# Output stores on two queues, a buffer for the second half's first rows, and six residual tiles

## What was changed

- Rows 0 to 15 of the second half are loaded into a buffer of their own, early, with the loads of the first half, and are normalised there after the second sweep of the first half. The first two sweeps of the second half read (and the first one writes) them there; rows 16 and up are in y as before.
- Each group's output store is split by partition half: SyncE issues half 0, ACT half 1. A store of either queue waits for the one two groups before it.
- In the first half POOL adds all eight lower residual groups, in the second groups 1, 3, 5 and 7.
- The residual has six tiles that are used in turn, not eight. Lower groups 6 and 7 are loaded after the stores of groups 0 and 1 are issued.
- Rows of groups 1 to 7 of the next half are loaded one group later: those of group m after the store of group m+1 is issued and the one of group m is done.

```diff
--- before.py
+++ after.py
@@ -813,6 +813,8 @@
 
 def sweeps(nc, sem, x1s, out, taps, gn2_scale, gn2_bias, bank):
 
+    RESBUFS = 6
+    EARLY = 16
...
         fresh = sb("fresh", [P, CHAINS, 2, CB, W2])
-        res = sb("res", [P, OUTS, 2, OUTBLOCKS, HB, SIDEW])
+        res = sb("res", [P, RESBUFS, 2, OUTBLOCKS, HB, SIDEW])
+        early = sb("early", [P, EARLY * LINE])
...
         turned = [sem(f"turned{c}") for c in range(CHAINS)]
-        res_in = [sem(f"res_in{m}") for m in range(OUTS)]
+        res_in = [sem(f"res_in{m}") for m in range(RESBUFS)]
         upper_added = sem("upper_added")
         added = {"dve": sem("added_dve"), "pool": sem("added_pool")}
-        out_done = [sem(f"out_done{q}") for q in range(2)]
+        early_in = [sem(f"early_in{k}") for k in range(EARLY // LOADROWS)]
+        out_done = [[sem(f"out_done{hp}_{q}") for q in range(2)] for hp in range(2)]
...
 
-        POOL_GROUPS = [list(range(1, OUTS))] * (HALVES - 1) + [[2, 5]]
+        POOL_GROUPS = [list(range(OUTS))] * (HALVES - 1) + [[1, 3, 5, 7]]
...
 
+        def res_turn(s, m, side):
+
+            n = s * SIDES * OUTS + (1 - side) * OUTS + m
+            return n % RESBUFS, n // RESBUFS
+
         def group_sum(s, m, side, eng, engine):
 
-            eng.wait_ge(res_in[m], 16 * RESLOADS * (s * SIDES + SIDES - side))
+            r, turn = res_turn(s, m, side)
+            eng.wait_ge(res_in[r], 16 * RESLOADS * (turn + 1))
             for dx in range(2):
                 v = y[:, BLOCK * (1 + m * OUTBLOCKS):BLOCK * (1 + (m + 1) * OUTBLOCKS)]\
                     .rearrange("p (n j a) -> p a n j", j=W2, a=2)[:, dx, :, side * SIDEW:(side + 1) * SIDEW]
-                last = engine.tensor_tensor(v, v, res[:, m, dx].rearrange("p i b j -> p (i b) j"), ALU.add)
+                last = engine.tensor_tensor(v, v, res[:, r, dx].rearrange("p i b j -> p (i b) j"), ALU.add)
             last.then_inc(upper_added if side else added[adder(s, m)[0]], 1)
...
+
+        def stored(s, m):
+            return 16 * PAIRS * ((s * OUTS + m) // 2 + 1)
+
+        def store(eng, s, m, hp):
+            if s > 0 or m >= 2:
+                eng.wait_ge(out_done[hp][m % 2], stored(s, m) - 16 * PAIRS)
+            for p in range(PAIRS):
+                dst = out[2 * p + s].rearrange("c (i a) w -> a c i w", a=2)
+                eng.dma_start(dst[hp, :, m * OUTBLOCKS:(m + 1) * OUTBLOCKS, :],
+                              y[hp * C:(hp + 1) * C, BLOCK:].rearrange("p (i b w) -> p b i w", b=HB, w=W)
+                              [:, p, m * OUTBLOCKS:(m + 1) * OUTBLOCKS, :]).then_inc(out_done[hp][m % 2], 16)
...
             def next_rows(s, k):
-                load_rows(s, k, k % INFLIGHT, 16 * ((s * LOADS + k) // INFLIGHT))
+                load_rows(s, k, k % INFLIGHT, 16 * (LOADS // INFLIGHT + (k - EARLY // LOADROWS) // INFLIGHT)
+                          if k - EARLY // LOADROWS >= INFLIGHT else None)
 
             def load_res(s, m, side):
+                r, turn = res_turn(s, m, side)
+                if turn > 0:
+                    used = s * SIDES * OUTS + (1 - side) * OUTS + m - RESBUFS
+                    us, um = used // (SIDES * OUTS), used % OUTS
+                    if used // OUTS % SIDES == 0:
+                        sp.wait_ge(upper_added, us * OUTS + um + 1)
+                    else:
+                        who, count = adder(us, um)
+                        sp.wait_ge(added[who], count)
                 for hp in range(2):
                     for dx in range(2):
...
+
...
                             load_rows(0, k * INFLIGHT + (INFLIGHT + r), r, k * 16 + 16)
+                    for k in range(EARLY // LOADROWS):
+                        sp.dma_start(early[:, k * LOADROWS * LINE:(k + 1) * LOADROWS * LINE]
+                                     .rearrange("p (h n) -> p h n", n=LINE),
+                                     x1s[:, :, k * LOADROWS:(k + 1) * LOADROWS, 1, :, :]
+                                     .rearrange("a c h b j -> (a c) h (b j)")).then_inc(early_in[k], 16)
+                if s > 0:
+                    sp.wait_ge(upper_added, (s - 1) * OUTS + OUTS)
                 for m in range(OUTS):
                     load_res(s, m, 1)
-                for m in range(OUTS):
-                    sp.wait_ge(upper_added, s * OUTS + m + 1)
+                for m in range(RESBUFS):
                     load_res(s, m, 0)
                 for m in range(OUTS):
                     who, count = adder(s, m)
                     sp.wait_ge(added[who], count)
-                    store(s, m)
-                    if s + 1 < HALVES:
-
-                        sp.wait_ge(out_done[m % 2], 16 * STORES * (m // 2 + 1))
-                        next_rows(s + 1, 2 * m)
-                        next_rows(s + 1, 2 * m + 1)
-            for q in range(2):
-                sp.wait_ge(out_done[q], 16 * STORES * HALVES * OUTS // 2)
+                    store(sp, s, m, 0)
+                    if m + RESBUFS < OUTS:
+                        load_res(s, m + RESBUFS, 0)
+                    if s + 1 < HALVES and m >= 1:
+                        for hp in range(2):
+                            sp.wait_ge(out_done[hp][(m - 1) % 2], stored(s, m - 1))
+                        if m >= 2:
+                            next_rows(s + 1, 2 * (m - 1))
+                            next_rows(s + 1, 2 * (m - 1) + 1)
+                if s + 1 < HALVES:
+                    for hp in range(2):
+                        sp.wait_ge(out_done[hp][(OUTS - 1) % 2], stored(s, OUTS - 1))
+                    next_rows(s + 1, 2 * (OUTS - 1))
+                    next_rows(s + 1, 2 * (OUTS - 1) + 1)
+            for hp in range(2):
+                for m in range(OUTS - 2, OUTS):
+                    sp.wait_ge(out_done[hp][m % 2], stored(HALVES - 1, m))
...
         def _(act):
+            def normalise(s, rows):
+                for b in range(HB):
+                    last = nc.scalar.activation(rows[:, b], rows[:, b], ACT.Identity,
+                                                bias=gn2_bias[:, s, b:b + 1], scale=gn2_scale[:, s, b:b + 1])
+                last.then_inc(rows_ready, LOADROWS)
+
+            def loaded(tensor, start):
+                return tensor[:, bass.ds(start, LOADROWS * LINE)].rearrange("p (h b j) -> p b h j", b=HB, j=W2)
+
...
-                        last.then_inc(rows_ready, LOADROWS)
+                if s == 0:
+                    with act.Fori(0, LOADS // INFLIGHT) as k:
+                        for r in range(INFLIGHT):
+                            act.wait_ge(rows_in[r], k * 16 + 16)
+                            normalise(0, loaded(y, k * (INFLIGHT * LOADROWS * LINE) + r * LOADROWS * LINE))
...
 
+                def next_normalise(k):
+                    n = k - EARLY // LOADROWS
+                    act.wait_ge(rows_in[k % INFLIGHT], 16 * (LOADS // INFLIGHT + n // INFLIGHT + 1))
+                    normalise(s + 1, loaded(y, k * LOADROWS * LINE))
+
+                if s + 1 < HALVES:
+                    for k in range(EARLY // LOADROWS):
+                        act.wait_ge(early_in[k], 16)
+                        normalise(s + 1, loaded(early, k * LOADROWS * LINE))
+                for m in range(OUTS):
+                    who, count = adder(s, m)
+                    act.wait_ge(added[who], count)
+                    store(act, s, m, 1)
+                    if s + 1 < HALVES and m >= 3:
+                        next_normalise(2 * (m - 2))
+                        next_normalise(2 * (m - 2) + 1)
+                if s + 1 < HALVES:
+                    for k in range(2 * (OUTS - 2), LOADS):
+                        next_normalise(k)
...
-                dve.wait_ge(rows_ready, s * H + LOADROWS)
+                dve.wait_ge(rows_ready, s * H + (EARLY if s > 0 else LOADROWS))
                 for c in range(CHAINS):
                     if s > 0:
                         dve.wait_ge(line_ready[c], s * LINES)
-                    nc.vector.tensor_copy(inner(line, c), row(0, c)).then_inc(line_ready[c], 1)
-                with dve.Fori(0, (STEPS - 1) // 2) as it:
-                    dve.wait_ge(rows_ready, it * 2 + (s * H + 3))
+                    nc.vector.tensor_copy(inner(line, c), early_row(0, c) if s > 0 else row(0, c))\
+                        .then_inc(line_ready[c], 1)
+                if s > 0:
+                    with dve.Fori(0, (EARLY - 2) // 2) as it:
+                        for half in range(2):
+                            for c in range(CHAINS):
+                                r = early_row(it * 2 + (1 + half), c)
+                                step(TD, c, half, r, r, it * 2 + (base + 1 + half))
+                    dve.wait_ge(rows_ready, s * H + EARLY + 1)
                     for half in range(2):
                         for c in range(CHAINS):
-                            r = row(it * 2 + (1 + half), c)
-                            step(TD, c, half, r, r, it * 2 + (base + 1 + half))
```

(59 more changed lines are left out.)

## The computation

```python
def _sweep(x, K, pad, reverse):          # along the first spatial axis
    ...
    def step(prev, xi):
        new = xi + jax.nn.relu(_slice_conv(prev, K, pad))
        return (new, new)
    _, rest = lax.scan(step, xs[0], xs[1:])
...
x = x + _L0_conv_ref(_gn(x), ...)
# _L1_conv_ref: the sweeps td, dt (over rows), then lr, rl (over columns), each on the result of the one before
x = x + _L1_conv_ref(_gn(x), L1_conv_kernel_td, L1_conv_kernel_dt, L1_conv_kernel_lr, L1_conv_kernel_rl)
```

## Baseline

| | before |
|---|---|
| time, median of 3 | 3249.05 us |
| span of the profiled execution | 3248.6 us |
| PE busy | 2833.8 us (87%) |
| DVE busy | 1934.5 us (60%) |
| ACT busy | 666.8 us (21%) |
| POOL busy | 509.1 us (16%) |
| residual loads | 512 of 64 KB |
| output stores | 128 of 256 KB |
| row loads of the sweeps | 32 of 1024 KB |

### Its profile

The page is one execution under the profiler, slowest core; times in us unless marked ns, Lnnn a source line. Parts: engine busy times, 40 slices in busy tenths (PEclk is TensorE's granted clock), DMA queues, the critical chain, the costliest instruction groups (busy, mean ns, idle before and its releaser), DMA issues. The chain is left out here.

```text
span 3248.6 us, 59497 instructions
## 1 busy us (share of the span) xinstructions
PE 2833.8 (87%) x21626; PEld 2546.0 (78%) x21626; DVE 1934.5 (60%) x4965; ACT 666.8 (21%) x1502; POOL 509.1 (16%) x315
## 2 busy tenths in 40 slices
PE   5968696554599999999999996999999999999980
PEld 2423282221599999999999996999999999999980
DVE  6657798999544444456666664444444466666661
ACT  1164223222500055520000000310355500000000
POOL 0065146777000000000000224000000000000410
PEclk9988898776799999999999998999999999999995
DMA  6300004777960000000000153861000000000428
GB/s 272 154 16 0 26 1 115 209 207 207 273 96 6 0 0 0 0 0 0 0 0 0 17 87 97 254 137 29 0 0 0 0 0 0 0 0 0 77 34 198
DMA packets 445717, 204.17 MB, mean 63 GB/s; under 512 B 274928, under 2 KB 439024, under 8 KB 439408
## 3 DMA queue, kind: packets, MB, share of 16 engines
q1 hardware_dynamic: 445680, 203.75, 24.3%
HBM read 136.59 MB, written 67.11 MB: 63 GB/s over the span
## 5 line engine op out<-in xcount | busy, mean ns | idle before, releaser
L973 PE MATMUL bank<-line,taps 128*128 128x128 f32 x20320 | 2274.8, 274 | 43.6 <-DVE line L1008 41.9
L973 PEld LDWEIGHTS bank<-line,taps 128*128 128x128 f32 x20320 | 2273.8, 191 | 44.5 <-DVE line L1008 42.4
L996 DVE SCALAR_TENSOR_TENSOR line<-bank,y 128x128 f32<-128x128 f32 x2032 | 676.1, 333 | 1058.0 <-PE bank L973 1054.8
L998 DVE SCALAR_TENSOR_TENSOR y<-bank,y 128x128 f32 (+1 forms) x1520 | 566.4, 373 | 0.0
L857 POOL TENSOR_TENSOR y<-y,res 128x1024 f32<-128x1024 f32 x50 | 124.5, 2530 | 2226.8 <-DVE y L998 2122.1
L953 ACT ACTIVATE y<-fresh 64x128 f32 (+1 forms) x1024 | 325.4, 318 | 654.0 <-DVE fresh L998 648.0
L655 PE MATMUL bank<-z,c 128*128 128x512 f32 x256 | 173.8, 844 | 115.1 <-ACT g L691 112.2
L655 PEld LDWEIGHTS bank<-z,c 128*128 128x128 f32 x256 | 67.3, 274 | 220.8 <-ACT g L691 152.7
L942 ACT ACTIVATE y<-y,gn_bias,gn_scale x128 | 93.7, 802 | 677.7 <-DMA y<-x_rows 676.3
L998 DVE SCALAR_TENSOR_TENSOR fresh<-bank,y 128x128 f32<-128x128 f32 x512 | 143.8, 281 | 0.0
L772 DVE SCALAR_TENSOR_TENSOR x<-fly,xc 128x512 f32<-128x512 f32 x96 | 128.8, 1393 | 12.1 <-POOL fly L719 12.1
(11 more groups left out here) (129 smaller groups left out, 995.7 us busy)
## 6 DMA issues: line engine op xcount, KB each, us to landing
xb<-in_x SPq DMA_DIRECT2D x16, 2048.0 KB, 16.9
xc<-in_x SPq DMA_DIRECT2D x32, 1024.0 KB, 5.8
x_rows<-x SPq DMA_DIRECT2D x64, 512.0 KB, 7.9
y<-x_rows SPq DMA_DIRECT2D x32, 1024.0 KB, 8.1
res<-x_rows SPq DMA_DIRECT2D x512, 64.0 KB, 2.7
out<-y SPq DMA_DIRECT2D x128, 256.0 KB, 4.9
taps<-in_kern SPq DMA_DIRECT2D x1, 1280.0 KB, 5.5
mat<-in_mats SPq DMA_DIRECT2D x1, 384.0 KB, 7.7
```

The lines of the kernel that those rows point to most:

```text
L973: last = nc.tensor.matmul(sums(c, sweep, parity), taps[:, sweep * SHIFTS + d, :], line[:, c, :, d:d + W2], start=(d == 0), stop=(d == SHIF ...
L996: nc.vector.scalar_tensor_tensor(out=inner(line, c), in0=sums(c, sweep, parity), scalar=0.0, in1=src, op0=ALU.max, op1=ALU.add).then_inc(l ...
L998: nc.vector.scalar_tensor_tensor(out=dst, in0=sums(c, sweep, parity), scalar=0.0, in1=src, op0=ALU.max, op1=ALU.add).then_inc(y_ready[c], 1)
```

## Expected

The kernel was taken as bound by the PE and DVE chain inside the sweeps, and by DMA at the boundary between the halves and in the tail. Sum: 3249 - 7 - 4 = 3238 us, range 3220 to 3256.

## On the chip

New time over old: 1.0019, so close to no change.

The changed kernel takes 3255.72 us, the median of 20 runs (3252.9 to 3259.64), against 3250.16 us (3246.73 to 3251.98) before: a ratio of 1.0019, with a 95% interval of 1.0012 to 1.0026. It is slower by 0.19%, which is small but clear of the noise. The profiled execution's span is 3253.1 us, against 3248.6 us.

What follows compares the result with a forecast made beforehand.

Steps and rivals of the forecast that it cites:

- the boundary between the halves: Between the halves: 25 us of PE idle time removed, a new stall of about 15 to 20 us, net gain 7 us.
- the tail: Behind the last sweep: stores and late residual groups together 82 us if the DMA engines set it; a gain of 4 us.
- The gap in front of half 2: At the start of half 2: PE's 28.89 us idle shrinks to about 4 us with rows 0 to 15 buffered; 25 us removed.
- A new wait in front of row 16: In half 2's first sweep: row 16, wanted near 2027, comes near 2042 behind stores and residual groups; stall 15 to 20 us.
- the residual group: In SyncE's program ahead of row 16: each group is 1.05 MB at 87 GB/s, 12 us, counted twice.
- 69 us for the stores: In the tail: two queues remove the limit of one, so the 82.28 us of stores would take 69 at full share.
- 13 us of full DMA time for the residual: In the tail: residual groups 6 and 7, 2.1 MB at 87 GB/s and a share of 0.55, now load there.
- The other side that the prediction named: Queues only share the stores' rate, residual adds 10 us to the tail, row 16 stall 26 us: about 3260 us; slower 0.14.

## Afterwards

### Why the prediction was wrong

The forecast was 3238 us, faster by 11 us; measured was 3255.72 us, slower by 5.6 us than 3250.16. The time lies just inside the stated range of 3220 to 3256, but the sign is wrong. The forecast had 7 us gained at the boundary between the halves and 4 us gained in the tail, the stretch behind the last sweep. In the profiled executions 0.5 us were lost up to the end of the last sweep and 4.0 us in the tail: both terms came out with the other sign.

**The main cause.** The early buffer and the second store queue each gain what they could, about 28 and 24 us, and the six residual tiles give both back. The early buffer takes 2 MB, which is the size of the two tiles that went, and so residual groups 6 and 7 are now loaded late, by SyncE, in front of the row load at the boundary and in front of its own stores in the tail. With these loads left out in both halves and all else as changed (the output then lacks this part of the residual), the kernel took 3203.63 us, 52 us less than 3255.72. With only their order at the boundary turned round, behind the row loads, it took 3231.36 us. With the tail's share of them issued by both engines it took 3238.6 us.

**The gap in front of half 2 goes: right, and better than forecast.** The prediction had PE restart after about 4 us, because the two copies of the first line had taken 4.14 us under POOL's adds. They took 0.35 us, and the gap went from 28.89 to 0.91 us. The copies now start at 1989.57 us, ahead of POOL's first add at 1989.79; before, they came into the middle of a chain of POOL's adds of 2.4 us each, and took 4.14 us. The same two copies at the start of the first half, where POOL is idle, took 0.22 us each in the kernel before. A wait for the running add would explain that. The Trainium skill, "SBUF — State Buffer", section "Who interferes with whom", says that DVE copies can enter a mode in which DVE and GpSimd contend for a shared pair of ports, and that whoever issues first holds it for the whole instruction. By that rule, the trace agrees; no run here took POOL away at the boundary to test it.

**A new wait in front of row 16, the first row outside the early buffer: the mechanism right, the size wrong, and with it the sign at the boundary.** The prediction listed the stores and the two residual groups that SyncE issues ahead of the row load and put that load's rows ready at 2042 us, for a stall of 15 to 20 us. PE went on at 2053.2 after 29.6 us. The term that was mis-sized is the residual group: 12 us each, by the rate of a stretch in which nothing else moved. The second one did take 12.29 us, with ACT's queue empty; the first took 22.97 us, as ACT's sixteen stores ran beside it, at 248 GB/s and a DMA share of 1.04 together. That is 11 us more than the forecast had for it, and the rows were ready 11 us later than forecast. The faster restart of PE also brought the start of the wait forward by some 3 us, from about 2027 to 2023.6. So 28 us gained in front of half 2 stand against 29.6 us lost in front of row 16. But for a small rest this stall is a matter of order and not of bandwidth: with the row load issued first and the same bytes it was 5.3 us.

The Trainium skill, "DMA: Bandwidth & Descriptors", section "Queues, rings and completion order", says that each DMA engine goes round-robin between the queues that have work for it, packet by packet. By that rule, the trace agrees: a residual load of 64 KB took SyncE 635 ns alone (median of 128), 1467 ns for the sixteen of group 6 in the tail, all beside ACT's stores (median), and 635 ns again for most of group 7, once ACT had stopped.

**The tail: the step that failed.** The prediction priced the tail as full DMA time, stores and residual together. It took one queue's 201 GB/s at a share of 0.84, scaled it to a full share, which is 69 us for the stores, added 13 us of full DMA time for the residual, and counted on a gain of 4 us. Both terms and the way to add them were off.
- The stores were not held by the DMA engines' share, but by going through one queue, which takes them from one partition half at a time. The kernel before, with only its last stores split over SyncE and ACT, ran them at 288 GB/s at a share of 1.11, issued them in 54 us, and took 3225.67 us against 3251.07. With both queues mostly on the same partition half it ran them at 240 GB/s and took 3242.88 us against 3250.79. Scaling a share to 1 was no bound.
- The residual does not fill spare DMA time. It holds SyncE for 24.41 and 17.04 us. ACT meanwhile issues 28 of its 32 stores by 3205.2, waits until POOL has added the late group 7 at 3221.8, and is done at 3227. SyncE then stores alone, at 218 GB/s, until 3249. Leaving the late loads out brings the tail from 94.9 to 66.9 us; sharing them between both engines brings it to 78.2 us. So of 28.0 us, 16.7 come from loading all of it through SyncE, ACT's wait included, and 11.3 stay with the loads.
- The gain of 24.2 us and the cost of 28.0 us make the tail about 4 us longer, where 4 us shorter was forecast.

The other side that the prediction named, a longer stall and 10 us more of tail for about 3260 us, is close to what came: 29.6 us of stall instead of 26, and 4.0 us of tail instead of 10. But its reason for the tail, that two queues only share the rate of the stores, is refuted by 288 GB/s against 201; that the time came near is luck in this term.

The Trainium skill, "SBUF — State Buffer", section "Can I just issue two DMAs to hit both halves?", answers with no: two such transfers at once brought 6% over one. The measurement differs for these stores of 256 KB in pieces of 512 B, and it decides: 201 GB/s from one queue, 240 from two that mostly read the same half, and 287 to 288 from two that read different halves.

**What was not tried.** The changed kernel without its early buffer, POOL's adding of group 0 by itself, and one store queue that takes the partition halves in turn, were not run; the 28 us of the buffer are read from the idle time in the traces, 28.89 us before and 0.91 us after. In the trace POOL's adds of groups 0 to 5 end at 2018.2, and those of groups 6 and 7 wait for the late residual, 5.97 and 11.81 us; at the boundary PE waited for row 16 and not for them.

### What to carry to other kernels

When a tile is taken away to make room, look where its load goes in the issuing engine's order: a load that had been off the path can now stand in front of one that the path needs, and here it cost nearly its whole issue time there (24.3 us of PE's wait went when only the order was turned round). Price such a load at the rate it has beside the other queue, not alone (here 23 us against 12.3), and put it behind the urgent load, or share it so that both queues end together. Store from two engines and from different partition halves when a tail is nothing but stores; that alone was worth 0.75%.

### What the runs showed of the hardware

- Output stores of 256 KB from one queue run at 201 GB/s at a DMA share of 0.84. Two queues give 240 GB/s (share 0.93) when both mostly read the same partition half, and 287 GB/s (share 1.11) when each reads its own half. The split that gives 240 also writes different images from the two queues, the one that gives 287 alternate rows of the same images, so the read side alone is not shown to be the cause.
- The DMA share of the windows exceeds 1 (1.11 with stores alone, up to 1.13 with the shared residual loads beside them), so what is missing to 1 is no measure of what a second queue can bring.
- Two DVE copies of 128x128 took 4.14 us together when they fell into a chain of POOL's adds, and 0.35 us when they came just ahead of it.
- A load of 64 KB held SyncE for 0.635 us alone and for 1.47 us (median) beside the stores of ACT's queue.
